# Eight-head attention: the values as weights of the last matmuls, sums by matmuls with ones, outputs that come out turned

## The edit

V is kept as [key block, head, 64] without the column of ones. In `product` V is now the weight (64 columns per head) and the exponentials stream, 256 queries at a time; the two heads of a step write partitions 0 to 63 and 64 to 127 of one bank. A second set of matmuls with ones as weights puts the sums of the same exponentials into the other half of the bank, on every partition. The outputs are thus turned already, and the transposes and ScalarE's copies before Wo go, with two steps of the unit. `divide` now takes the reciprocal of 128x256 sums, four times a unit, where it took that of 128x4, also four times.

```diff
-                                 K=by_block(K, KT4), Q=by_block(Q, 2), V=cut([P, KT4 * H * (HD + 1) + HD])))
+                                 K=by_block(K, KT4), Q=by_block(Q, 2), V=cut([P, KT4, H, HD])))
...
-            rs = keep3([P, 4])
...
-            atts = [behind_xn[:, k * 512:(k + 1) * 512] for k in range(2)]
-            attTs = [a.rearrange("p (k d) -> p k d", k=HB) for a in atts]
-            yln = atts[0][:, 0:2 * P].rearrange("p (t d) -> p t d", t=2)
+            attT = behind_xn[:, 0:HB * S].rearrange("p (k d) -> p k d", k=HB)
+            yln = attT[:, 0, :].rearrange("p (t d) -> p t d", t=2)
...
                 def product(n):
-                    nonlocal obs
+
+
                     k, half = divmod(n, 2)
-                    if n % 4 == 0:
-                        obs = [banks.take(N, u, "o", n // 4, i, hold=True) for i in range(2)]
-                        for b in obs:
-                            pe.wait_ge(*b.clear)
+                    if half == 0:
+                        b = banks.take(N, u, "o", k, hold=True)
+                        pe.wait_ge(*b.clear)
+                    b = banks(N, u, "o", k)
                     pe.wait_ge(*banks(N, u, "v", KT4 - 1).read)
-                    for e in range(2):
-                        h = 2 * k + e
-                        p = halves("p", u, n, e)
-                        pe.wait_ge(*banks(N, u, "s", n, e).read)
-                        for i in range(2):
-                            for j in range(2):
-                                m = T.matmul(obs[i].ap[:, tile_cols(h % 4)],
-                                             p.ap[:, j * S + i * P:j * S + (i + 1) * P],
-                                             Vv[:, ((2 * half + j) * H + h) * (HD + 1):((2 * half + j) * H + h) * (HD + 1) + P],
-                                             start=n % 4 == 0 and e == 0 and j == 0, stop=half == 1 and j == 1,
-                                             skip_group_check=True)
-                            if n % 4 == 3 and e == 1:
-                                m.then_inc(obs[i].full[0])
-                                banks.give(obs[i])
-                        if n % 4 == 3 and e == 1:
-                            halves.give(p, obs[1].full)
-                        else:
-                            halves.give(p, (sem("l3x_product"), 14 * u + n // 4 * 7 + n % 4 * 2 + e + 1))
-                            m.then_inc(p.read[0])
+                    ps = [halves("p", u, n, e) for e in range(2)]
+                    for j in range(2):
+                        for e, (p, r) in enumerate(zip(ps, SIDES)):
+                            pe.wait_ge(*banks(N, u, "s", n, e).read)
+                            T.matmul(b.ap[r, 0:S], Vv[:, 2 * half + j, 2 * k + e, :], p.ap[:, j * S:(j + 1) * S],
+                                     start=n % 2 == 0 and j == 0, stop=half == 1 and j == 1, skip_group_check=True)
+                    for j in range(2):
+                        for e, (p, r) in enumerate(zip(ps, SIDES)):
+                            m = T.matmul(b.ap[r, S:2 * S], ones[:, 0:HD], p.ap[:, j * S:(j + 1) * S],
+                                         start=False, stop=half == 1 and j == 1, skip_group_check=True)
+                            if j == 1 and half == 0:
+                                m.then_inc(sem("l3x_product"))
+                    for e, p in enumerate(ps):
+                        halves.give(p, b.full if half else (sem("l3x_product"), 8 * u + 2 * k + e + 1))
+                    if half:
+                        m.then_inc(b.full[0])
+                        banks.give(b)
 
...
                 product(H - 1)
                 yield
                 yield
-                for i in range(2):
-                    b = banks.take(N, u, "attT", i)
-                    pe.wait_ge(*b.clear)
-                    pe.wait_ge(*banks(N, u, "o", 1, i).read)
-                    for k in range(HB):
-                        m = T.transpose(b.ap[:, tile_cols(k)], atts[i][:, tile_cols(k)], ident)
-                    m.then_inc(b.full[0])
-                yield
-                yield
                 b = banks.take(N, u, "y")
                 pe.wait_ge(*b.clear)
+                pe.wait_ge(*banks(N, u, "o", HB - 1).read)
                 for i in range(2):
-                    pe.wait_ge(*banks(N, u, "attT", i).read)
                     for k in range(HB):
-                        m = T.matmul(b.ap[:, tile_cols(i)], attTs[i][:, k, :], Wo[:, k, :],
+                        m = T.matmul(b.ap[:, tile_cols(i)], attT[:, k, tile_cols(i)], Wo[:, k, :],
                                      start=k == 0, stop=k == HB - 1, skip_group_check=True)
...
-                for k, z in enumerate(sets):
-                    V.memset(z["V"], 1.0).then_inc(*dve.tell(sem("l3x_ones"), k + 1))
 
...
-                def divide(hq):
-                    for i in range(2):
-                        b = banks(N, u, "o", hq, i)
-                        o = b.ap.rearrange("p (h e) -> p h e", e=P)
-                        dve.wait_ge(*b.full)
-                        dve.settle()
-                        V.reciprocal(rs, o[:, :, HD]).then_inc(*dve.step())
-                        dve.settle()
-                        if u and hq == 0:
-                            dve.wait_ge(*banks(N, u - 1, "y").full)
-                        V.tensor_tensor(by_head(atts[i][:, hq * 256:(hq + 1) * 256]), o[:, :, 0:HD],
-                                        rs.unsqueeze(2).to_broadcast([P, 4, HD]), ALU.mult).then_inc(
-                            *dve.tell(*b.read))
+                def divide(k):
+                    b = banks(N, u, "o", k)
+                    dve.wait_ge(*b.full)
+                    dve.settle()
+                    if u and k == 0:
+                        dve.wait_ge(*banks(N, u - 1, "y").full)
+                    V.reciprocal(attT[:, k, :], b.ap[:, S:2 * S]).then_inc(*dve.step())
+                    dve.settle()
+                    V.tensor_tensor(attT[:, k, :], b.ap[:, 0:S], attT[:, k, :], ALU.mult).then_inc(
+                        *dve.tell(*b.read))
 
                 for n in range(H):
-                    if n == 4:
-                        divide(0)
-                    yield
-                divide(1)
-                yield
-                yield
+                    if n % 2 == 0 and n:
+                        divide(n // 2 - 1)
+                    yield
+                divide(HB - 1)
...
-                        A.activation(Vh[:, i, :, 0:HD], by_head(b.ap), ACT.Copy).then_inc(*act.tell(*b.read))
+                        A.activation(z["V"][:, i, :, :], by_head(b.ap), ACT.Copy).then_inc(*act.tell(*b.read))
...
-                yield
-                yield
-                for i in range(2):
-                    b = banks(N, u, "attT", i)
-                    act.wait_ge(*b.full)
-                    A.activation(atts[i], b.ap, ACT.Copy).then_inc(*act.tell(*b.read))
```

More of the change, by code:

```diff
@@ L2227, in on_pe @@
                 yield
-                obs = []
                 def product(n):
-                    nonlocal obs
                     k, half = divmod(n, 2)
-                    if n % 4 == 0:
-                        obs = [banks.take(N, u, "o", n // 4, i, hold=True) for i in range(2)]
-                        for b in obs:
-                            pe.wait_ge(*b.clear)
+                    if half == 0:
+                        b = banks.take(N, u, "o", k, hold=True)
+                        pe.wait_ge(*b.clear)
@@ L2407, in on_act @@
                 K, Q = z["K"], z["Q"]
-                Vh = z["V"][:, 0:KT4 * H * (HD + 1)].rearrange("p (k h e) -> p k h e", k=KT4, e=HD + 1)
                 yield from nothing(u, 3)
@@ L2418, in on_act @@
                 yield
-                act.wait_ge(sem("l3x_ones"), min(u, 1) + 1)
                 set_free(act, u)
```

## What the kernel has to compute

```python
def _L3_xattn_ref(x, latents, mask, ...):
    DIM, DIM_HEAD, HEADS, SCALE = (128, 64, 8, 8.0)
    ...
    q = latents @ Wq
    kv_input = jnp.concatenate([x, latents], axis=1)
    kv = kv_input @ Wkv
    k, v = jnp.split(kv, 2, axis=-1)
    ...
    sim = jnp.einsum('bhid,bhjd->bhij', q, k) * SCALE
    ...
    attn = jax.nn.softmax(sim.astype(jnp.float32), axis=-1).astype(sim.dtype)
    out = jnp.einsum('bhij,bhjd->bhid', attn, v)
    out = out.transpose(0, 2, 1, 3).reshape(b, m, INNER)
    return layer_norm(out @ Wo, ln_o_w, ln_o_b)
```

## Baseline

| what | value |
|---|---|
| median of three runs | 1640.78 us (1639.87 to 1641.72) |
| profiled execution: its own time, its span | 1638.29 us, 1637.0 us |
| PE busy | 1208.4 us (74%), 10716 instructions |
| PEld (weight loads) busy | 919.3 us (56%) |
| DVE busy | 843.2 us (52%) |
| ACT busy | 699.8 us (43%) |
| mean granted TensorE clock | 0.841 of full speed |
| 1300 to 1350 us: PE, DVE, ACT busy | 49.45, 13.47, 40.11 of 50 us; granted clock 1.00 |
| 1200 to 1250 us: PE, DVE, ACT busy | 36.03, 35.92, 13.88 of 50 us; granted clock 0.73 |

### One profiled run, no edit

How to read it: one execution, slowest core, us unless ns; L and a number is a source line. 1 busy time by engine, 2 the same in 40 slices (tenths; PEclk the granted TensorE clock), 3 DMA queues, 4 the chain that set the end, 5 groups by cost and what they waited for, 6 DMA issues and landing times. The chain is left out here.

```text
span 1637.0 us, 28062 instructions
## 1 busy us (share of the span) xinstructions
PE 1208.4 (74%) x10716; PEld 919.3 (56%) x10716; DVE 843.2 (52%) x2319; ACT 699.8 (43%) x1405; POOL 471.4 (29%) x888
## 2 busy tenths in 40 slices
PE   5786956957958998558678648598958896889254
PEld 3554956846946785334335525366746674668243
DVE  4676205345554445676584573746275626552712
ACT  1212635722625554235427426245824482447021
POOL 2213330054033112233402321253134423421323
PEclk8877988977988999678769859789988898889677
DMA  8004873534503141000002600022410341135164
GB/s 246 2 1 141 249 236 104 161 125 137 172 18 113 52 159 51 1 1 1 1 0 115 197 1 1 3 68 74 131 40 31 107 137 40 43 94 143 39 194 136
DMA packets 140713, 145.84 MB, mean 89 GB/s; under 512 B 13346, under 2 KB 124962, under 8 KB 139938
## 3 DMA queue, kind: packets, MB, share of 16 engines
q1 hardware_dynamic: 133410, 129.35, 25.8%
q0 software_dynamic: 7168, 14.69, 2.9%
HBM read 106.90 MB, written 37.09 MB: 88 GB/s over the span
## 5 line engine op out<-in xcount | busy, mean ns | idle before, releaser
L310 POOL TENSOR_SCALAR rsq_v<-moment 128x2 f32<-128x2 f32 (+1 forms) x28 | 6.4, 228 | 420.6 <-DVE moment L301 393.8
L2841 DVE TENSOR_TENSOR slabG<-bank,slabG 128x256 f32<-128x256 f32 x48 | 20.3, 423 | 131.2 <-ACT slabG L2904 131.2
L2921 POOL DMA_INDIRECT L3f_rows<-xn,slabG x64 | 63.7, 995 | 75.8 <-DVE slabG L2803 57.5
L1765 DVE TENSOR_REDUCE slabA<-bank 128x2 f32<-128x512 f32 x128 | 78.5, 683 | 2.5 <-PE bank L1639 2.5
L2345 DVE TENSOR_REDUCE slabW<-slabC 128x8 f32<-128x512 f32 x48 | 32.9, 685 | 90.5 <-ACT slabC L2426 90.5
L2362 DVE TENSOR_REDUCE slabB<-bank 128x1 f32<-128x512 f32 x128 | 78.1, 680 | 0.3
L2244 PE MATMUL bank<-slabB,slabW 128*128 128x128 f32 x512 | 72.9, 287 | 2.9 <-ACT slabW L2467 2.9
L2244 PEld LDWEIGHTS bank<-slabB,slabW 128*128 128x128 f32 x512 | 65.3, 199 | 12.7 <-issue 8.6
L1832 ACT ACTIVATE slabE<-bank 128x512 f32<-128x512 f32 x112 | 57.9, 619 | 31.9 <-PE bank L1678 31.6
L1046 POOL DMA_INDIRECT slabA<-L0f_made,slabA x32 | 30.3, 948 | 125.7 <-DMA L0f_made<-slabA 116.5
L875 ACT ACTIVATE slabA<-bank,slabA 128x128 f32<-128x128 f32 x184 | 52.6, 373 | 26.6 <-PE bank L771 26.5
(11 more groups left out here) (470 smaller groups left out, 3486.1 us busy)
## 6 DMA issues: line engine op xcount, KB each, us to landing
slabA<-e_w_dram SPq DMA_DIRECT2D x46, 578.0 KB, 4.5
slabB<-e_w_dram SPq DMA_DIRECT2D x28, 768.0 KB, 4.4
slabE<-L3f_rows SPq DMA_DIRECT2D x48, 256.0 KB, 3.5
L3f_made<-slabC SPq DMA_DIRECT2D x48, 256.0 KB, 2.6
slabD<-e_w_dram SPq DMA_DIRECT2D x64, 128.0 KB
ctxT<-e_w_dram SPq DMA_DIRECT2D x64, 128.0 KB
L3f_rows<-slabG SPq DMA_DIRECT2D x4, 1536.0 KB, 17.9
L0f_rows<-slabG SPq DMA_DIRECT2D x2, 1472.0 KB, 9.3
```

The lines of the kernel that those rows point to most:

```text
L1765: V.tensor_reduce(nmx[:, :, c, 32 * j + HD:32 * j + HD + 1], b.ap.rearrange("p (i s) -> p i s", i=2), AX.X, ALU.max, negate=True).then_inc ...
L2921: G.indirect_dma_start(sent[u % 2][r], bass.IndirectOffsetOnAxis(ap=to[u % 2][:, k, 2 * t + r:2 * t + r + 1].bitcast(U32), axis=0), xn[:, ...
```

## Expected

TensorE was taken as the limit for most of each unit, with waits on VectorE, GpSimd and ScalarE between units. 4 + 8 + 5 - 6 = 11 us saved, about 1630 us; predicted 1631 us, range 1618 to 1648.

## Timing with the edit

Run time stayed within half a per cent, up by 0.32%.

The changed kernel takes 0.32% longer: 1644.3 against 1638.9 us (medians of 42 runs each), ratio 1.0032, 95% interval 1.0018 to 1.0047. The prediction was 1631 us.

A forecast was written before the change was run, and what follows sets the result against it.

The forecast's parts named there:

- the charge for VectorE: Four longer reciprocals per unit, 46 us in all; three fall where VectorE has room, the last before the output projection: 6 us lost.
- the savings: On TensorE: 4 us from 64 product calls, 8 us of work and 5 us of waiting at the ends of units.
- The products: TensorE's product calls: with the two array halves fully overlapping, a call falls from 1.78 to about 1.72 us; 64 save some 4.
- The 1.72: Microseconds forecast for one new product call on TensorE with full overlap of the halves, against 1.78 for the old call.
- the prediction's own row: Profile row for the old product call: sixteen loads and matmuls, eight per 0.89 us, 111 ns per 128 columns.
- The rival that was named: In product calls, halves overlap no better than in L2696: 2.05 us a call, about 1651 us; chance of slower 0.19.
- The ends of the units: Eight transposes and two ScalarE copies per unit go, 8 us; half the 10.9 us TensorE waited for copies, 5 us.

## Review

### Why the prediction was wrong

The main cause of the measured 5 us is the length of the new reciprocals. Four times a unit VectorE takes the reciprocal of 256 columns, in 1.76 us where it took 0.18. With the reciprocals cut to 16 columns (the other 240 columns are left without one, so this measures a price and computes something else) the changed kernel takes 0.9938 of the kernel before (0.9913 to 0.9964), against 1.0032 (1.0018 to 1.0047) as it stands. The length thus costs 0.94%, about 15 us.

The forecast was 17 us saved on the products and at the ends of units, less 6 us for the divisions on VectorE: 11 us saved. The kernel lost 5. Of these 16 us, 9 are the charge for VectorE, 15 us instead of 6. The other 7 are the savings: with short reciprocals the changed kernel saves 0.62%, about 10 us, instead of 17. By the intervals each of these sizes is known to some 5 us.

The charge for VectorE is the step that failed first. The prediction sized the reciprocals rightly (1.6 us each and 46 us in all; measured 1.76 and 50). It then said that three of a unit's four divisions fall where VectorE has room, and charged 6 us. But a division also keeps the accumulator bank of its products. Eight banks are handed to TensorE's matmuls in turn, and the next one was often just this bank: in the timeline a projection that needs nothing of the division waits 2.3 us for it. Such waits came to 23.0 us in 19 places. Holding the bank back until the next one of its kind is taken, with the long reciprocals kept, brought them to 2.9 us and the time to 0.9946 (0.9922 to 0.9970). What the length costs beyond the bank is some 0.54%, about 9 us (with the late bank, 0.9946 with long reciprocals and 0.9892 with short ones); part of it seems to stand at the ends of units, where the division, the layer norm and the scaling of the next unit's K and Q follow one another on VectorE.

What the prediction did not see is that the kernel before paid for the same bank. Three times a unit's sixth step took 9.8 to 11.3 us there; in the one that was read, TensorE waited 3.5 us for a division and then ran for a time at half its clock. With the bank given back late, the kernel before takes 0.9902 (0.9873 to 0.9931). The change happened to move these three places apart (the step takes 5.1 us) and put nineteen smaller waits elsewhere. On even terms, both with the late bank, the changed kernel is at 0.9946 and the one before at 0.9902: still no gain. Only with short reciprocals as well is it level, at 0.9892. So the bank, which costs 0.98% in the old form and 0.86% in the new, does not separate the two; the length of the reciprocals does.

The products. It was forecast that two heads in two halves of the array would overlap fully, that a call would fall from 1.78 to 1.72 us, and that this would save 4 us. The 1.72 does not follow from the prediction's own row: sixteen matmuls of 222 ns, two at a time, take 1.78 us, as long as the old call. They do overlap: pairs start within 10 ns of each other, 0.22 us apart. The Trainium skill, in "TensorE: Matmul & The Clock Gate", section "Part 3: Packing small matmuls — row/col tiling", says that matmuls in different tiles of the array run at the same time; this trace agrees. But no time is saved: a call takes 1.87 us from its first matmul to the matmul behind it, and the old one, counted so, 1.89. The matmuls behind a call lose a little, so that a step woven with the projections takes 5.08 us instead of 4.99; if all 64 calls pay this 0.09 us, that is a loss of some 6 us at full clock (an estimate), not a gain of 4. The rival that was named, halves that overlap badly, did not happen.

The ends of the units. Transposes, copies and the 10.9 us of waits for the copies are gone, as forecast, and were to give 13 us. The work did go: from the first scores to the last addition TensorE is busy 500.7 us with late bank and short reciprocals, and 510.8 in the kernel before with the late bank. But that stretch takes 635.7 and 636.1 us, so what TensorE no longer works, it waits. The two steps that went with the transposes moved the rest of the weave, the fixed order in which the steps of the units are laid into one another. The layer norm of a unit's output now stands ahead of the scaling of the next unit's K and Q on VectorE, and in the changed kernel as it stands the scaling starts 8.6 us after GpSimd begins with the roots of the norms that it needs, not 5.0. TensorE waits 54.0 us for the scaling instead of 17.0, and still 60.9 with late bank and short reciprocals; there the time from the last scores of units 2, 4 and 6 to the first of the next is 40.2 to 40.6 us, where it is 36.3 in the kernel before with the late bank. Other waits shrank, and the steps of other units too. With two empty steps put back the order is the old one, and that time 36.2 us, yet the kernel takes 1.0171 (1.0128 to 1.0214), and TensorE waits longer for the banks under division, 30.9 us, again in 19 places. The two empty steps together with the late bank were not run, so what the order costs by itself, and how the lost savings divide between the calls and the moved weave, stays open.

### What to carry to other kernels

When a result stays in an accumulator bank until another engine has read it, ask what the ring of banks hands out next: a reader that is off the critical path can stop TensorE through the bank, and giving the bank back one turn later had no cost that shows and was worth 0.9 to 1.0% in two forms of this kernel. Try such a repair on the kernel before as well: here the changed kernel so repaired looks 0.5% faster than the kernel before, and is 0.4% slower than that kernel with the same repair. A broadcast of sums by matmuls turns a division by a few columns into one by as many as the outputs; price the reciprocal by columns, 6 ns each here, and place it by who needs its buffers. Where programs of engines are woven by steps, taking steps away moves everything else, and the effect of the move can be larger than that of the work removed: two empty steps put back cost 1.4% here, about 23 us.

### What the runs showed of the hardware

Reciprocals cost by the column: 1758 ns for 256, 258 ns for 16, so 6.25 ns per column, where a multiply of the same 256 columns takes 424 ns in all. The Trainium skill, in "VectorE: DVE Perf Modes", section "First, the fixed hardware budget", has the reciprocal as an iterated division with a repeat count of 8. It gives no time; that the reciprocal of these columns takes 4.1 times as long as their multiply fits, but does not show the count.

Where the layer norm of the changed kernel falls beside GpSimd's scaling, its last multiply, addition and sum take 1.27, 1.15 and 1.15 us; in the kernel before they took 0.42, 0.43 and 0.43 us with GpSimd done. VectorE and GpSimd side by side in the changed kernel:

```profile
1454.83 3.40 POOL L2313 TENSOR_TENSOR slabB<-slabB,slabW 128x512 f32<-128x512 f32 x3
1454.88 1.27 DVE L2376 TENSOR_TENSOR xn<-xn,slabW 128x256 f32<-128x256 f32 x1
1456.18 1.15 DVE L2378 TENSOR_TENSOR xn<-xn,slabW 128x256 f32<-128x256 f32 x1
```

GpSimd's three take 1.13 us each, and VectorE's three end 0.2 to 0.3 us after one of them each, as if the two took turns. The Trainium skill, in "SBUF — State Buffer", section "SBUF: two separate sides", calls the pair of ports that the two engines share an exclusive lock, also for a VectorE operation with two inputs in SBUF, when GpSimd's reads SBUF too; that each of these operations ends only behind one of GpSimd agrees, though no run here shows the lock itself.
